# A low-rank layer with a router: the order of loads at the beginning, the bias rows, the slots of the loop and the last entry

### What does this kernel compute?

```python
# x (8, 512, 2048) f32, ids (8,), A (8, 2048, 16), B (8, 16, 2048), weight (2048, 2048), bias (2048,),
# gate_w, in_channel_scale, out_channel_scale (8, 2048)
def reference(x, ids, A, B, weight, bias, gate_w, in_channel_scale, out_channel_scale):
    Bx = jnp.einsum('bni,bri->bnr', x, B[ids])
    xf = jnp.einsum('bnr,bor->bno', Bx, A[ids])            # rank 16
    routing = softmax(xf @ gate_w.T, axis=-1)              # 8 experts
    in_scale, out_scale = routing @ in_channel_scale, routing @ out_channel_scale
    return x + (xf * in_scale @ sign(weight).T * out_scale + bias)
```

### Which lines change?

x's first entry is loaded in four quarters in turns with W's first row blocks, and B goes ahead of both. Its chunks are copied to `x_T` by ScalarE and VectorE in shares, and `x_T` has eight buffers in place of four. The bias is read once as a single row, split into three bf16 rows by GpSimd together with the eight rows of the out scales, and spread over the 128 partitions by four bf16 products of TensorE with ones, which VectorE copies; before, a DMA read it 128 times. GpSimd makes g of the second entry alone. In the loop the next entry's chunks 4 to 15 go two to a slot, in slots 0 to 5 (before, one or two to a slot, in slots 0 to 7); the products go into slots 1, 3, 5 and 7, the fold into slot 7, p's transposes into slot 14. In the last entry GpSimd adds two of each four tiles (one before), and the out scales alternate between two banks of PSUM. The second entry of x is loaded in blocks of rows, each as soon as W's buffer is free.

```diff
-    XTB = 4
-    assert CQ * CT == P and BW <= CT and XTB == CQ
+    XTB = 8
+    assert CQ * CT == P and BW <= CT and XTB == 2 * CQ
...
-        FIRST = {1: 5, 2: 7, 3: 8, 4: 10, 5: 11, 6: 12, 7: 14, 11: 16, 12: 17, 13: 18, 14: 19}
-        SECOND = {0: 4, 1: 6, 3: 9, 6: 13, 7: 15}
+        FIRST = {1: 5, 2: 7, 3: 9, 4: 11, 5: 13, 6: 15, 11: 16, 12: 17, 13: 18, 15: 19}
+        SECOND = {0: 4, 1: 6, 2: 8, 3: 10, 4: 12, 5: 14}
         assert sorted([*FIRST.values(), *SECOND.values()]) == list(range(CQ, C + CQ))
-        GROUP = {1: 0, 3: 1, 6: 2, 8: 3}
-        FOLD = 8
+        GROUP = {1: 0, 3: 1, 5: 2, 7: 3}
+        FOLD = 7
         TAKE = FOLD + 1
-        PTR = UN - 1
+        PTR = UN - 2
...
+        X0_ACT = (0, 2, 4, 6, 8, 10)
...
+        POOL_TS = (0, 2)
...
+        def os_bank(ahead, s):
+
+            return psM[:] if not ahead and s % 2 else psOs[:]
...
+            sp.dma_start(rows32[E:E + 1, :], bias.rearrange("(a o) -> a o", a=1)).then_inc(bias_in, 16)
+            sp.wait_ge(order_ok, 3)
+            first = entry(x_v, 0)
+            X_AHEAD = {0: 0, 2: 1, 4: 2, 6: 3}
             for w in range(WT):
-                if w == 1:
-                    sp.dma_start(brows[:], lora_b.rearrange("a r i -> (a r) i")).then_inc(b_in, 16)
-                if w == 3:
-                    sp.wait_ge(order_ok, 3)
-                    first = entry(x_v, 0)
-                if w in X_LOAD:
-                    load_x(first, 0, X_LOAD[w])
-                if w == 4:
-                    sp.dma_start(ofull, ocs.rearrange("e (j n) -> (e j) n", n=P)).then_inc(ocs_in, 16)
+                if w in X_AHEAD:
+                    load_x(first, 0, X_AHEAD[w])
+                if w == 8:
+                    sp.wait_ge(opart_ok, 3)
+                    for i in range(PARTS):
+                        sp.dma_start(oparts[BIAS + i:BIAS + i + 1, :], rows16[E:E + 1, i, :]).then_inc(bparts_in, 16)
                 if w >= 4:
                     sp.wait_ge(sign_ok, w - 3)
                 sp.dma_start(xb[:, 1, w % 4, :], w_v[w]).then_inc(w_in[w % 4], 16)
-            sp.dma_start(biasb[:], bias.rearrange("(a o) -> a o", a=1).broadcast_to([P, O])).then_inc(bias_in, 16)
-
-            sp.wait_ge(opart_ok, 3)
             for i in range(PARTS):
                 for jj in range(PARTS):
                     row = (i * PARTS + jj) * E
-                    sp.dma_start(oparts[row:row + E, :].rearrange("e (j n) -> e j n", n=P),
-                                 op16[jj]).then_inc(ostack_in, 16)
-            sp.wait_ge(sign_ok, WT)
+                    sp.dma_start(oparts[row:row + E, :], rows16[0:E, jj, :]).then_inc(ostack_in, 16)
+
+
             second = entry(x_v, 1)
-            for q in range(Q):
-                load_x(second, 1, q)
+            for t in range(T):
+                sp.wait_ge(sign_ok, WT - T + t + 1)
+                sp.dma_start(xb[:, 1, t, :], second[:, t, :]).then_inc(x_in[1][t], 16)
...
+            pool.wait_ge(folds_ok, 1)
+            for b in range(2):
+                take_weights(a01[b], b)
+
             pool.wait_ge(scale_ok, 1)
+            for b in range(2):
+                take_unscale(a01[b], b)
...
+            def split_rows(step):
+                if step == 0:
+                    pool.wait_ge(ocs_in, 16)
+                    pool.wait_ge(bias_in, 16)
+                    nc.gpsimd.tensor_copy(rows16[:, 0, :], rows32).then_inc(opart_ok, 1)
+                if step == 1:
+                    pool.wait_ge(opart_ok, 1)
+                    nc.gpsimd.tensor_tensor(rows32, rows32, rows16[:, 0, :], ALU.subtract).then_inc(osplit, 1)
+                if step == 2:
+                    pool.wait_ge(osplit, 1)
+                    nc.gpsimd.tensor_copy(rows16[:, 1, :], rows32).then_inc(opart_ok, 1)
+                if step == 3:
+                    pool.wait_ge(opart_ok, 2)
+                    nc.gpsimd.tensor_tensor(rows16[:, 2, :], rows32, rows16[:, 1, :], ALU.subtract).then_inc(opart_ok, 1)
+
+            scale_for(a01[0], 1, None)
+            for grp in range(Q):
+                if grp >= 2:
+                    pool.wait_ge(glow_ok, grp - 1)
+                g_full(a01[0], grp)
+                if grp >= 1:
+                    split_rows(grp - 1)
+            split_rows(3)
+            scale_for(a01[1], 2, Q)
+            pool.wait_ge(glow_ok, Q)
+            for grp in range(Q):
+                if grp >= 2:
+                    pool.wait_ge(glow_ok, Q + grp - 1)
+                g_full(a01[1], grp)
+                g_rounds(1, grp)
...
+                pool.wait_ge(biasb_ok, q + 1)
...
-                        xs = xb[:, k.par, POOL_T, q * QW:(q + 1) * QW]
-                        nc.gpsimd.tensor_tensor(xs, xs, scaled[:, s % OSB], ALU.add).then_inc(pool_out_ok, 1)
+                        for t in POOL_TS:
+                            s = T * q + t
+                            pool.wait_ge(mul_done, k.at(UN, s + OSB + 1))
+                            xs = xb[:, k.par, t, q * QW:(q + 1) * QW]
+                            nc.gpsimd.tensor_tensor(xs, xs, scaled[:, s % OSB], ALU.add).then_inc(pool_out_ok, 1)
...
+            evac_x0(0)
+            evac_x0(2)
+            sign(0)
+            sign(1)
+            evac_x0(4)
+            evac_x0(6)
+            high(0)
+            sign(2)
+            high(1)
+            sign(3)
+            evac_x0(8)
+            high(2)
+            evac_x0(10)
+            sign(4)
+            high(3)
+            sign(5)
+            sign(6)
+            sign(7)
+            evac_acc(Q)
+            for w in range(8, WT):
+                sign(w)
+                if w == 9:
+                    exps(1)
+                if w == 12:
+                    evac_pr(0, 1)
+                if w % 4 == 0:
                     if w == 8:
                         act.wait_ge(btr_done, Q)
                         act.wait_ge(bcur_ok, 6)
                     q = w // 4 - 2
                     act.wait_ge(m_done, q + 1)
                     evac_m(0, q, psM2[q % 2]).then_inc(m_ok, 1)
-            evac_x(C - 1, C, Q - 1)
...
-                        evac_x(u, k.at(C, C + u + 1), k.at(Q, Q + u // CQ))
+                        evac_x(u, k.at(C, C + u + 1), k.at(Q, Q + u // CQ - 1))
...
+                    nc.scalar.activation(scaled[:, s % OSB, :], os_bank(ahead, s), ACT.Copy).then_inc(oscale_ok, 1)
...
+                        evac_x(u, k.at(C, C + u + 1), k.at(Q, Q + u // CQ - 1))
...
+            def evac_bias(q):
+                dve.wait_ge(brow_done, q + 1)
+                V.tensor_copy(biasb[:, q * QW:(q + 1) * QW], psPre[:, 1]).then_inc(biasb_ok, 1)
...
             dve.wait_ge(a_in, 16)
+            V.tensor_copy(achunks.rearrange("p c (a r) -> p a c r", a=NA), acol[:]).then_inc(achunks_ok, 1)
             V.tensor_reduce(absmax[:, 0:NA], acol[:].rearrange("p a c r -> p a (c r)"), AX.X, ALU.max,
                             apply_absolute_value=True).then_inc(max_ok, 1)
-            V.tensor_copy(achunks.rearrange("p c (a r) -> p a c r", a=NA), acol[:]).then_inc(achunks_ok, 1)
...
+            between = {"shift": [8, 9], "routing": [10], "rows": [11], "part 2": range(12, WT)}
             for op in SOFTMAX_OPS:
                 softmax(fixed, op)
+                for w in between.get(op, []):
+                    evac_w(w)
+                    if w >= 12:
+                        evac_bias(w - 12)
...
                 for jj in range(CQ):
                     i = mm(psA[jj * CT:(jj + 1) * CT, :], bcur[:, par, grp * CQ + jj, :],
-                           xT[:, jj].rearrange("p t n -> p (t n)"), start=(grp == 0), stop=(grp == Q - 1))
+                           xT[:, (grp * CQ + jj) % XTB].rearrange("p t n -> p (t n)"), start=(grp == 0), stop=(grp == Q - 1))
...
+            def bias_rows(q):
+                if q == 0:
+                    pe.wait_ge(bparts_in, 16 * PARTS)
+                    pe.wait_ge(ones_ok, 1)
+                else:
+                    pe.wait_ge(biasb_ok, q)
+                mm(psPre[:, 1], ones[BIAS:BIAS + PARTS, :], oparts[BIAS:BIAS + PARTS, q * QW:(q + 1) * QW],
+                   start=True, stop=True).then_inc(brow_done, 1)
...
             mm(psA[:, 0:E], accs[:, 0:P], fold[:, 0:E], start=True, stop=True).then_inc(ga_done, 1)
-
-            transpose_w(1)
+            pe.wait_ge(max_ok, 2)
+            mm(psMax[0:NA + 1, :], absmax[:], ident[:], start=True, stop=True).then_inc(amax_done, 1)
+
+            pe.wait_ge(bt_ok, 2)
+            transpose_x0(0)
+            transpose_x0(1)
             pe.wait_ge(rw_ok, 1)
             pe.wait_ge(spread_ok, 2)
             for jj in range(CQ):
                 i = mm(psA[jj * CT:(jj + 1) * CT, 0:NA * E], spread[:], rw[:].rearrange("p a e -> p (a e)"),
                        start=True, stop=True)
             i.then_inc(gfold_done, 1)
+            pe.wait_ge(rowpow_ok, 1)
+            mm(psMax[:, 0:NA + 1], rowmax[:, 1:2].broadcast_to([NA + 1, P]), ident[0:NA + 1, 0:NA + 1],
```

(164 more changed lines are left out.)

182 lines of the change are left out of this document (66 added, 116 removed).

### What did one profiled run look like?

One profiled execution on the slowest core, in us unless ns is written; L12 is line 12 of the kernel. 1 busy time (PEld: TensorE's weight loads), 2 busy tenths in 40 slices (PEclk: granted clock), 3 DMA queues, 4 the chain that ended last, 5 costly groups with the idle time before them and its releaser, 6 DMA issues.

```text
span 409.7 us, 6138 instructions
## 1 busy us (share of the span) xinstructions
PE 375.7 (92%) x1982; PEld 198.7 (49%) x1982; DVE 215.1 (53%) x412; ACT 210.6 (51%) x354; POOL 244.4 (60%) x237
## 2 busy tenths in 40 slices
PE   0759989999999999999999999999999999998894
PEld 0645645655554545454545454555554555554331
DVE  5652332256953345365943245465933245366995
ACT  1567976465844334465834344456734344465552
POOL 3351205999789433199899241399899151499022
PEclk9979999999999999999999999999999999999998
DMA  7999995907765353267566253276566445262366
GB/s 238 416 410 411 411 421 158 354 2 258 256 207 207 102 206 107 99 239 276 206 207 218 102 193 142 100 252 225 209 206 208 161 146 187 103 226 103 136 241 239
DMA packets 40957, 87.98 MB, mean 215 GB/s; under 512 B 4698, under 2 KB 5850, under 8 KB 38618
## 3 DMA queue, kind: packets, MB, share of 16 engines
q1 hardware_dynamic: 40922, 87.53, 58.5%
HBM read 53.67 MB, written 33.55 MB: 213 GB/s over the span
## 4 chain that ended last, share of the span: by engine, by line
PE 71%; DMA 9%; POOL 7%; ACT 6%; issue 3%; SPq 1%; DVE 1%; ACTq 1%; POOLq 0%; DVEq 0%
PE ps_m L849 22%; PE ps_pre L998 20%; PE ps_x_T L826 11%; DMA x_rows<-in_L_ffn_weight_dram 9%; PE ps_p_T L835 7%; POOL x_rows L436 6%; PE ps_oscale L996 6%; PE ps_pre L849 2%; ACT scaled L535 2%; ACT scaled L592 2%; PE ps_p_T L843 1%; ACT m_rows L512 1%; PE ps_p_T L858 1%; ACT x_T L509 1%; SPq L311 0%
## 5 line engine op out<-in xcount | busy, mean ns | idle before, releaser
L436 POOL TENSOR_TENSOR x_rows<-x_rows,bias_rows 128x512 f32<-128x512 f32 x128 | 158.0, 1273 | 14.0 <-DMA bias_rows<-in_L_ffn_bias_dram 14.0
L803 DVE TENSOR_TENSOR ps_pre<-ps_pre,scaled 128x512 f32<-128x512 f32 x124 | 86.3, 696 | 141.8 <-ACT scaled L592 113.2
L509 ACT ACTIVATE x_T<-ps_x_T 128x512 f32<-128x512 f32 x128 | 73.9, 597 | 112.4 <-PE ps_x_T L826 98.9
L998 PE MATMUL ps_pre<-m_rows,p_T 128*128 128x512 f32 x256 | 131.3, 593 | 0.3 <-DVE x_rows L794 0.3
L849 PE MATMUL ps_m<-sign_w_T,g_parts 128*128 128x512 fp8e4 x448 | 104.6, 381 | 0.0
L592 ACT ACTIVATE scaled<-ps_oscale 128x512 f32<-128x512 f32 x128 | 76.3, 596 | 25.3 <-PE ps_oscale L996 25.1
L826 PEld LDWEIGHTS ps_x_T<-ident,x_rows 128*128 128x128 f32 x512 | 61.3, 142 | 55.6 <-issue 47.6
L794 DVE TENSOR_TENSOR x_rows<-ps_pre,x_rows 128x512 f32<-128x512 f32 x124 | 85.6, 690 | 3.3
L462 POOL TENSOR_TENSOR g_parts<-g_full,g_parts 128x512 f16<-128x512 f32 x24 | 27.9, 1161 | 88.3 <-ACT g_parts L503 88.3
L826 PE MATMUL ps_x_T<-ident,x_rows 128*128 128x128 f32 x512 | 76.0, 277 | 0.0
L849 PEld LDWEIGHTS ps_m<-sign_w_T,g_parts 128*128 128x128 f16 x448 | 43.7, 98 | 55.6 <-issue 13.3
(11 more groups left out here) (109 smaller groups left out, 166.1 us busy)
## 6 DMA issues: line engine op xcount, KB each, us to landing
x_rows<-in_x_dram SPq DMA_DIRECT2D x32, 1024.0 KB, 5.1
out_dram<-x_rows SPq DMA_DIRECT2D x31, 1024.0 KB, 4.3
x_rows<-in_L_ffn_weight_dram SPq DMA_DIRECT2D x16, 1024.0 KB, 11.0
a_cols<-in_L_cond_A_dram SPq DMA_DIRECT2D x1, 1024.0 KB, 6.1
m_rows<-in_L_cond_B_dram SPq DMA_DIRECT2D x1, 1024.0 KB, 9.0
bias_rows<-in_L_ffn_bias_dram SPq DMA_DIRECT2D x1, 1024.0 KB, 10.5
out_dram<-x_rows SPq DMA_DIRECT2D x4, 256.0 KB, 3.2
out_scale_stack<-p_T SPq DMA_DIRECT2D x9, 32.0 KB
```

The costliest lines, as they stand in the source:

```text
L436: nc.gpsimd.tensor_tensor(xs, xs, biasb[:, q * QW:(q + 1) * QW], ALU.add).then_inc(xbias_ok, 1)
L509: nc.scalar.activation(xT[:, u % XTB], psT[:, u % 2, :].rearrange("p (t n) -> p t n", t=T), ACT.Copy).then_inc(xT_ok, 1)
L803: V.tensor_tensor(to, pre, by, ALU.mult).then_inc(mul_done, 1)
L998: mm(psPre[:, bank(k, s)], pT[:, k.par, t, :], m[:, sl], start=True, stop=True).then_inc(pre_done, 1)
```

### How fast was the old version?

| what | value |
|---|---|
| median of 3 runs | 411.31 us (411.05 to 411.4) |
| the profiled execution's own time, its span | 411.48 us, 409.7 us |
| TensorE products busy | 375.7 us, 92% of the span |
| VectorE, ScalarE, GpSimd busy | 215.1, 210.6, 244.4 us |
| mean granted TensorE clock | 0.989 |
| chain that ended last, by engine | PE 71%, DMA 9%, POOL 7%, ACT 6% |
| DMA | 87.98 MB, mean 215 GB/s |
| GpSimd's addition of bias to x, 128 of 128x512 | 158.0 us, 1273 ns each |
| VectorE's multiplication and addition, 124 of 128x512 each | 696 and 690 ns each |
| copy of a chunk to `x_T`, 128 of 128x512 | 597 ns each |

### What happened to the run time?

About level: a run takes 0.42% more time than it did.

The changed kernel takes 413.35 us (median of 20 runs, 411.51 to 414.8) against 411.37 us for the kernel before (20 runs, 411.05 to 412.26). The ratio is 1.0042 with a 95% interval of 1.0033 to 1.0051: slower by 0.4%. The forecast was 403.0 us.

A forecast was written before the change was run, and what follows sets the result against it. TensorE was taken to bound the kernel, busy 375.7 of 409.7 us. From 411.3 us, 4 (beginning), 3 (loop) and 1.3 (last entry) come off, giving 403.0 us, with 398.5 to 408.5 holding it 8 times in 10.

The forecast's parts named there:

- About 4 us less in the beginning: Beginning, up to the loop: 1 us from the first wait, 3 from the hole, 1 from the clock, less 0.9 given back.
- the first wait: Beginning: TensorE's first wait of 10.2 us shrinks by 1 us, since the copy of A goes ahead of the maximum.
- The split ends about when the queue drains: Beginning, before W's row block 8: GpSimd's split of nine rows expected to end near 39 us, about when the queue drains.
- The forecast of "slower": Split ends 10 us after the queue drained and bare slots give back the loop's gain: 413 us; chance of slower 0.07.
- 3 us from filling the early hole: Beginning, TensorE busy only 4.45 us from 20 to 30 us: x's transposes and products fill this, 3 us less.
- Nothing lost after 40 us: Beginning, from 40 us to the loop: the prediction's sum has no term for a loss there.
- 1 us from the clock: Beginning, granted clock of 0.75 from 20 to 30 us: 1 us gained.
- Give back 0.9 us for the bias products: Beginning: the four bias products cost 0.9 us, set against the gains there.
- 3 us less in the loop: Loop: earlier transposes of p and eight x_T buffers take most of the 4.0 and 2.1 us waits; 3 us less.
- 1.3 us less in the last entry: Last entry: VectorE keeps 24 of 28 operations, TensorE's 16 slots set the end, the entry's wait goes; 1.3 us less.

### Why was the prediction wrong?

**The outcome and its main cause.** The kernel became slower, 413.35 us for 411.37 us, because its beginning became longer: the loop starts at 85.62 us instead of 80.96 us in the profiled executions, and some 3.4 us later by an estimate from the medians. Two waits do most of this together. SyncE waits 10.3 us for GpSimd's split of nine rows before it loads W's row block 8, and from 42 to 44 us the DMA moves 12 GB/s where it moved 422 before. And ScalarE, working in order, puts copies that must wait for TensorE ahead of two of W's signs. With the wait put before block 12 alone the kernel took 412.1 us, with ScalarE's order changed alone 413.45 us, and with both 410.28 us, a ratio of 0.9968 (0.9951 to 0.9985) to the kernel before. So the two edits bring back 3.1 of the 3.4 us, and neither does so alone. The gain of 0.3% over the kernel before stands only in the executions with a high granted clock: five at 0.996 or more had a median of 409.59 us, five at 0.994 or less 411.85 us, and the kernel before, at 0.982 to 0.994, took 411.68 us.

**"About 4 us less in the beginning", wrong in sign.** The sum counted gains of the first 40 us and took what follows as given. Three of its steps failed; the first wait, counted at 1 us, did shrink by 1.1 us, and the clock gave about what was counted.

- *The split ends about when the queue drains.* It was forecast to end near 39 us, and this was named as what could make the kernel slower, at 413 us, with a chance of 0.07 for slower in all. Its operations were even a little cheaper than estimated (subtractions of 4.08 us for 4.8, casts of 1.88 and 2.35 us for 2.3). But GpSimd stood waiting 2.00 and 0.73 us for VectorE between them, the split ended at 41.84 us, and three small rows took another 1.91 us of issue ahead of W, so that block 8 was issued at 43.83 us. The forecast of "slower" asked for 10 us of delay, and a gap of some four was enough. The mechanism was seen and its price and chance were set too low. It reaches the loop as late loads: of two profiles at a clock near 1.00, with the gap and without it, W's block 13 is signed at 64.07 and 64.09 us, and only the loads of x's second entry make TensorE wait 0.71 us more. With ScalarE's order changed in both, the loop starts at 84.05 us with the gap and 83.29 us without it. The Trainium skill ("GPSIMD Engine Reference", 4.1 Engine selection) says that GpSimd is about two times slower than VectorE where an operation has two inputs, and near line rate with one. The trace agrees for two inputs: 1.27 us against 0.69 us for an addition of 128x512. For one input no run has the same cast on VectorE; on GpSimd itself the casts of 9x2048 took 1.88 and 2.35 us beside 4.08 us for a subtraction.
- *3 us from filling the early hole.* In the first 40 us TensorE was idle for 18.03 us before and 16.42 us after; 1.1 us of this is the shorter first wait, so the hole gave 0.5 us. Having x there earlier does not fill it: each of the four products of x stands right behind the transposes of its own group and waits 0.6 to 0.8 us for the last copy, 3.0 us in all, and waits for W's signs take another 3.3 us before 40 us (1.04, 0.62 and 1.60 us).
- *Nothing lost after 40 us.* From 40 us to the loop TensorE was idle for 1.64 us before and 4.77 us after. This term was missing from the sum. With both waits mended it was 2.60 us. ScalarE's order was not looked at, and it sets the signs: the copies of p's transposes stand between the signs of blocks 12 and 13, which began 5.6 us apart. The Trainium skill ("PSUM — Partial Sum Buffer", Engine vs sequencer instructions) says that ScalarE's queue is strictly first in, first out. The trace agrees: block 13's sign starts only at 66.34 us, right behind copies that had waited 2.17 us.

With all of this TensorE stood idle for 1.5 us more up to the loop, and was busy for 3.1 us more (64.44 us for 61.30), of which the bias products are 1.54 us. Some 1.5 us belongs to this one execution: its first product of x starts at 20.66 us, and at 19.12 us in the profile of the kernel with the old last entry, which has the same beginning.

*1 us from the clock* was about right, and it was luck. TensorE ran at the half clock (1.2 GHz) for 6.8 us before and 3.4 us after; the windows of these two stretches, before and then after:

```profile
24.96:31.78 6.82, 5.53 (x29) 3.99 (x30) 2.58 (x4) 4.97 (x6) 3.50 (x10) 0.50 1.03 409
31.28:34.70 3.42, 2.88 (x17) 2.46 (x18) 3.42 (x3) 1.11 (x2) 2.69 (x2) 0.50 1.00 405
```

Both lay mostly over work. From the same instructions at the full clock (eight transposes of x in 1.04 us for 1.92, eight products of m in 1.89 us for 2.82) it is estimated that the half clock cost 2.5 us before and 1.3 us after. But no part of the change holds this gain: the profiles with ScalarE's order changed, alone and with the later wait, had 0.66 from 30 to 40 us, which is 6.8 us again, and that of the kernel with the later wait alone had 1.00 throughout.

**"Give back 0.9 us for the bias products", too small, and the other half of the sum was left out.** They took 1.54 us of TensorE. But the forecast never priced the broadcast DMA that they replace. With it put back, and no wait for the split before W's end, the kernel took 415.28 us, 3.2 us more than with the products and the later wait: the broadcast's megabyte stands ahead of x's second entry, which TensorE then waits for 2.3 us. Against that, the products are one of the good parts of the change; a broadcast placed behind x's second entry was not tried.

**"3 us less in the loop", wrong.** The seven entries took 304.38 us before and 304.47 us after. The wait for x_T of 2.1 us is gone and p's transposes do come earlier: the four entries that keep their m gained 0.55, 0.24, 0.46 and 0.19 us. But the three that make a new m, where TensorE was idle for 0.24 us in 40 (from 120 to 160 us before the change), had nothing to gain and lost 1.20, 0.17 and 0.16 us. The first of them now waits 0.82 us for a load of x, since chunk 8 is taken one slot earlier. With the loop's tables as before, all seven entries took the old times again to a hundredth of a microsecond, and the kernel 413.69 us. The step that failed was to add up waits over the loop and take most of them as gain, without asking which entries had them and what comes next when they are gone.

**"1.3 us less in the last entry", right.** It went from 24.3 to 22.8 us, as forecast by the mechanism: TensorE's slots there are now 1.07 to 1.08 us throughout, and before, one in four took up to 1.33 us because of VectorE. With GpSimd's share and the second bank undone together, the stretch took 24.5 us again; which of the two brings it was not separated.

**What stays open.** With both waits mended, the beginning is still no shorter than before (the loop starts at 83.29 us in a profile that is 1.6 us above its median). The waits named above, for x's copies and for signs before 40 us, are its largest; another order of x and W in the first 40 us was not tried. What each of the two edits is worth alone is known only to about a microsecond, for the runs scatter by 2 to 3 us. And the traces show where the gap costs 0.7 to 0.8 us, while the median falls by 3.2 us when the gap is taken away from the kernel with the new order of ScalarE; the rest of it was found in no trace.

### What carries over to other kernels?

Before a wait is put into an in-order queue, work out when its condition comes true along the whole chain of the engine that makes it, with that engine's own waits, and compare it with when the queue runs dry; a small transfer that is needed late belongs late in the queue. Price a replaced transfer as well as what replaces it, by what stands behind it in the queue. And where a loop has entries of two kinds, count waits by kind: what is idle in one kind is no gain in the other. And where two delays run side by side, taking one away shows little; only the experiment that takes both away shows what they cost.

### What was not expected of the hardware?

The half clock need not fall in the same place from one execution to the next: the changed kernel and the one with the loop's old tables have the same beginning, and up to the loop the profile of the first shows a mean granted clock of 0.98, that of the second 1.00. The changed kernel's runs scatter by 3.3 us (411.51 to 414.8), those of the kernel before by 1.2 us (411.05 to 412.26). That the half clock makes this scatter is argued and not shown. For it speaks that the executions at 0.994 or less are the slower ones in the kernel with both waits mended (median 411.85 against 409.59 us) and in the changed kernel (414.15 against 413.02 us); against it, that the second pair lies only 1.1 us apart, and that the kernel with ScalarE's order changed alone took 412.45 and 412.85 us at 0.990 and 413.07 us at 1.000.
